# Moments of a layer normalisation: two accumulating ACT passes in place of VectorE's statistics

## The edit

The row moments of the first normalisation are made by ACT, at the same part 8.5. A first pass of eight Identity activations, one for each tile, accumulates minus the mean; a second of eight Square activations with that as bias accumulates the sum of squared deviations. What they write elementwise goes to the first half of `v_dt`, and is not read. The scale 1/D is applied in the Ln that follows, and the shift becomes a plain product. The second normalisation's moments stay on VectorE.

```diff
-        stat = sb("stat", [P, TT, 6], F32)
-        mv = sb("mv", [P, TT, 2], F32)
+        less_mean = sb("less_mean", [P, TT], F32)
+        spread = sb("spread", [P, TT], F32)
...
+        unread = v_dt[:, 0, :].rearrange("p (t d) -> p t d", d=D)
...
+            def centre(n):
+
+                act.wait_ge(s_x, 16 * (n + 1))
+                for t in range(TT):
+                    last = act.activation(unread[:, t, :], x_sb[:, t, :], ACT.Identity, scale=-1.0 / D,
+                                          accum_out=less_mean[:, t:t + 1])
+                last.then_inc(s_stat, 1)
+                apart(act)
+                act.wait_ge(s_stat, n + 1)
+                for t in range(TT):
+                    last = act.activation(unread[:, t, :], x_sb[:, t, :], ACT.Square, bias=less_mean[:, t:t + 1],
+                                          accum_out=spread[:, t:t + 1])
+                last.then_inc(s_mv, 1)
+
-            def inverse_std(n, var, r, s_var, s_ln, s_done):
+            def inverse_std(n, var, scale, r, s_var, s_ln, s_done):
                 act.wait_ge(s_var, n + 1)
-                act.activation(r[:, :], var[:, :, 1], ACT.Ln, bias=eps[:, 0:1]).then_inc(s_ln, 1)
+                act.activation(r[:, :], var, ACT.Ln, scale=scale, bias=eps[:, 0:1]).then_inc(s_ln, 1)
...
             def early_part(j, k):
+                if k == 8.5:
+                    centre(j)
                 if k == 9.5:
-                    inverse_std(j, mv, rstd, s_mv, s_lnv, s_rstd)
+                    inverse_std(j, spread[:, :], 1.0 / D, rstd, s_mv, s_lnv, s_rstd)
...
+            early_part(0, 8.5)
             early_part(0, 9.5)
             for part in PARTS:
                 prepare_part(0, part, Banks(0, 0, 0, 0, [PREPARE]))
                 if part == 8:
+                    early_part(1, 8.5)
                     early_part(1, 9.5)
...
             def early_part(j, k):
-                if k == 8.5:
-                    dve.wait_ge(s_x, 16 * (j + 1))
-                    moments(j, x_sb, stat, mv, s_stat, s_mv)
                 if k == 11.5:
-                    shifts(j, mv, rstd, shift, s_rstd, s_shift)
+                    dve.wait_ge(s_rstd, j + 1)
+                    dve.tensor_tensor(shift[:, :], less_mean[:, :], rstd[:, :], ALU.mult).then_inc(s_shift, 1)
```

More of the change, by code:

```diff
@@ L766, in finish_part @@
                 if k == 9.5:
-                    inverse_std(f, mv2, rstd2, s_mv2, s_lnv2, s_rstd2)
+                    inverse_std(f, mv2[:, :, 1], 1.0, rstd2, s_mv2, s_lnv2, s_rstd2)
                 if k == 11:
```

## The program it belongs to

```python
h = _layernorm(x, axis=-1) * (1 + ca) + sa          # the first normalisation; x is 16 x 512 x 128
x = x + ga * _L0_attn_ref(h, ...)                   # projections, causal convolution, state scan, gate, projection
h = _layernorm(x, axis=-1) * (1 + cb) + sb          # the second normalisation
x = x + gb * _L0_ffn_ref(h, ...)                    # routing to one of 8 experts, expert layers

def _layernorm(x, axis=-1, eps=1e-05):
    m = jnp.mean(x, axis=axis, keepdims=True)
    v = jnp.var(x, axis=axis, keepdims=True)
    return (x - m) / jnp.sqrt(v + eps)
```

## Baseline

| | before |
|---|---|
| time, median of 3 (lowest to highest) | 1100.95 us (1098.36 to 1102.02) |
| the profiled execution, its time and its span | 1098.08 us, 1096.3 us |
| VectorE (DVE) busy | 925.4 us, 84% |
| TensorE (PE) busy | 823.6 us, 75% |
| GpSimd (POOL) busy | 747.2 us, 68% |
| ACT busy | 637.2 us, 58% |

### One profiled run, no edit

How to read it: one execution, slowest core, us unless ns; L and a number is a source line. 1 busy time by engine, 2 the same in 40 slices (tenths; PEclk the granted TensorE clock), 3 DMA queues, 4 the chain that set the end, 5 groups by cost and what they waited for, 6 DMA issues and landing times.

```text
span 1096.3 us, 21276 instructions
## 1 busy us (share of the span) xinstructions
PE 823.6 (75%) x6943; PEld 734.4 (67%) x6964; DVE 925.4 (84%) x1328; ACT 637.2 (58%) x877; POOL 747.2 (68%) x410
## 2 busy tenths in 40 slices
PE   3378788877978697778777877787767663699995
PEld 1266677676767576667666766676656562699995
DVE  2599899879987998899789978997899884488885
ACT  4777586757684768565856585658544412233331
POOL 2098697667885888687768776877678534166665
PEclk9689889879996998899889988998898875799998
DMA  2640660078128512960297028802850358444442
GB/s 64 218 110 1 167 170 20 24 168 184 35 73 209 136 48 66 209 145 29 73 187 160 29 74 185 161 29 76 208 119 29 87 177 230 114 131 139 128 141 63
DMA packets 97198, 126.40 MB, mean 115 GB/s; under 512 B 17584, under 2 KB 74240, under 8 KB 97152
## 3 DMA queue, kind: packets, MB, share of 16 engines
q1 hardware_dynamic: 90176, 107.67, 41.0%
q0 software_dynamic: 6400, 17.34, 4.3%
q10 hardware_dynamic: 576, 0.79, 0.2%
HBM read 96.15 MB, written 25.42 MB: 111 GB/s over the span
## 4 chain that ended last, share of the span: by engine, by line
PE 27%; DVE 20%; issue 14%; ACT 8%; DMA 3%; SPq 2%; DVEq 2%; POOL 2%; ACTq 0%; POOLq 0%
DVE h L1058 12%; PE y L1342 8%; PE drive L1322 6%; ACT decay L634 3%; PE y L1429 2%; PE drive L1416 2%; DVE dt L905 2%; PE side L1217 1%; DMA uz<-x 1%; PE side L1301 1%; DMA decay<-sorted_d 1%; PE side L1261 1%; DVE e_dt L897 1%; SPq L491 1%; POOL sorted_d L559 1%
## 5 line engine op out<-in xcount | busy, mean ns | idle before, releaser
L580 POOL TENSOR_TENSOR h<-h,c_rep 128x1024 f32<-128x1024 f32 x250 | 586.5, 2348 | 235.9 <-DVE h L1058 232.1
L1058 DVE TENSOR_TENSOR_SCAN h<-decay,drive 128x512 f32<-128x512 f32 x512 | 588.3, 1200 | 69.8 <-PE drive L1322 61.8
L634 ACT ACTIVATE decay<-dt,a_neg 128x1024 f32<-128x1024 bf16 x256 | 278.1, 1144 | 132.8 <-DVE h L1058 132.6
L1322 PE MATMUL drive<-diag,duT 128*128 128x128 bf16 x2048 | 267.5, 286 | 94.5 <-DVE h L1058 93.9
L1342 PE MATMUL y<-ident_f,h 128*128 128x128 f32 x2048 | 304.2, 297 | 30.7 <-ACT y_sb L763 28.4
L1322 PEld LDWEIGHTS drive<-diag,duT 128*128 128x128 bf16 x2048 | 209.1, 113 | 137.4 <-DVE h L1058 97.0
L1342 PEld LDWEIGHTS y<-ident_f,h 128*128 128x128 f32 x2048 | 262.2, 157 | 34.4 <-ACT y_sb L763 20.7
L596 POOL DMA_INDIRECT out<-h2T,ids x72 | 90.3, 1254 | 67.4 <-DVE h2T L1158 50.6
L836 ACT ACTIVATE uz<-drive 128x512 f32<-128x512 f32 x72 | 43.0, 598 | 85.6 <-PE drive L1416 85.3
L1416 PE MATMUL drive<-decay,c_rep 128*128 128x128 f32 x576 | 70.1, 282 | 0.7 <-ACT decay L827 0.7
L1416 PEld LDWEIGHTS drive<-decay,c_rep 128*128 128x128 f32 x576 | 68.5, 198 | 1.1 <-ACT decay L827 1.1
(11 more groups left out here) (152 smaller groups left out, 837.5 us busy)
## 6 DMA issues: line engine op xcount, KB each, us to landing
c_rep<-c_rows_d SPq DMA_DIRECT2D x64, 512.0 KB, 10.8
diag<-diag_d SPq DMA_DIRECT2D x112, 256.0 KB, 12.2
decay<-sorted_d SPq DMA_DIRECT2D x72, 128.0 KB
decay<-sorted_d SPq DMA_DIRECT2D x72, 64.5 KB
x_sb<-x_in SPq DMA_DIRECT2D x9, 512.0 KB, 3.7
diag_d<-h SPq DMA_DIRECT2D x16, 256.0 KB, 11.9
x<-x_in SPq DMA_DIRECT2D x8, 512.0 KB, 17.6
h<-x SPq DMA_DIRECT2D x7, 512.0 KB, 4.0
```

The source lines that it names most:

```text
L580: pool.tensor_tensor(hk, hk, c_rep[:, pair, :, b * SEQ:(b + 1) * SEQ], ALU.mult).then_inc(s_hc, 1)
L634: last = act.activation(decay[:, DECAY_SLOT[k], s, :], dt[:, half, :], ACT.Exp, scale=a_neg[:, half, 2 * pair + s:2 * pair + s + 1])
L1058: last = dve.tensor_tensor_scan(h[:, k % H_RING, s, t0], decay[:, DECAY_SLOT[k], s, t0], pairs[:, :, s], 0.0, ALU.mult, ALU.add)
L1322: last = pe.matmul(drive[:, b, n * 2 * BLK:(n + 1) * 2 * BLK], duT[:, half, b * BLK_B + n, :], diag[:, pair, :, b * BLK_B + n, :], start=T ...
```

## A guess before measuring

The prediction took ACT's queue ahead of the copy of y as the bound at parts 8 to 10. Turns 53 us, start-up 5 and 4 us make 62 us, less 4: 1101 + 58 = 1159 us, 8 times in 10 between 1140 and 1184 us.

## Measured

New time over old: 1.0407, so slower.

| | before | after |
|---|---|---|
| time, median (lowest to highest) | 1101.34 us (1098.36 to 1102.02, 4 runs) | 1147.66 us (1140.59 to 1150.41, 4 runs) |
| ratio to before, 95% interval | | 1.0407 [1.0363, 1.0452] |
| the profiled execution, its span | 1096.3 us | 1148.4 us |
| VectorE busy | 925.4 us | 906.4 us |
| ACT busy | 637.2 us | 686.8 us |

The account below looks back on a forecast made before the run.

Parts of the forecast that it names:

- Which engine sets the pace at parts 8 to 10: At these parts of a turn the ACT queue, not VectorE; TensorE waits 4.16 us, VectorE's next scan 3.68 us.
- VectorE's relief is worth nothing: 2.3 us per turn leave VectorE just ahead of scans ending in 3.68 us idle; it only reaches the wait earlier.
- The passes cost 7.6 us a block: Sixteen ACT activations ahead of the copy of y: 6.4 us plus 1.2 us; seven blocks in the turns, 53 us.
- The start-up costs 9 us: Ahead of the turns: first block's moments some 5 us more, second block behind the gates perhaps 4 us.
- ACT's later gaps give 4 us back: ACT's later idle gaps take back 4 us of the 62 us added.
- The way to a faster kernel: ACT's later idle gaps swallow the passes, VectorE's 16 us return in full: 1085 us; faster by over 0.3%: 0.03.

## Afterwards

### Why the prediction was right, and where a size was off

The main cause: the 16 activations per row block were put into ACT's queue where ACT set the pace, ahead of its copy of y. TensorE, which works in order, cannot go on with its sums until that copy is made, and VectorE's scans then lack drives. In one turn, read instruction by instruction, the copy came 13.01 us after ACT's table load in place of 7.39 us, later by exactly the 5.62 us of the passes. TensorE's waits for it in the seven turns grew from 24.9 to 69.6 us together. VectorE's waits for drives grew from 61.8 to 115.1 us over the kernel, and the profiled span from 1096.3 to 1148.4 us. With the passes left out of the turns the kernel took 1109.78 us (1105.5 to 1117.12), so in the turns they cost some 38 us of the 46 us. With the same passes moved from part 8.5 of the turn to its part 13, where ACT had a gap of 7.2 us, it took 1116.89 us; moved just behind the copy, at part 10, 1123.11 us. Place, not amount, made most of the price.

Point by point, against the predicted 1159 us (1140 to 1184 us) and the measured 1147.66 us:

- *Which engine sets the pace at parts 8 to 10*: ACT, as forecast. It was read from rows of before: ACT without idle time from the table load up to the copy of y (not through all the gate activations, as was said: the last of them had 1.11 us of idle time ahead), TensorE 4.16 us idle for it and the next scan 3.68 us idle for TensorE. Over the whole kernel ACT was only 58% busy and VectorE 84%, and those shares would have pointed the other way.
- *VectorE's relief is worth nothing*: right. With VectorE's moments put back beside ACT's the kernel took 1144.46 us, no slower than without them, and its waits for drives were 18 us shorter. The saved work had become waiting.
- *The passes cost 7.6 us a block*: this term was mis-sized; they take 5.62 us. The forecast took 0.40 us for each of the sixteen from the normalisation's activations, called that the least, 6.4 us, and added 1.2 us for accumulator outputs and the wait between the passes. The first part was too dear. The normalisation's activations take 478 ns each and read a scale and a bias for each partition, [128,1] operands; the first pass's read none and take 293 ns, the second's read one and take 386 ns. The eight of the normalisation overlap by some 0.09 us, 3.19 us in all; without accumulators and with the same overlap the passes would take an estimated 8 x (0.20 + 0.29) = 3.9 us. The second part was about right: the passes' activations do not overlap, each step takes 0.29 or 0.39 us, so that 5.62 - 3.9 = 1.7 us are left for the sixteen reads of the accumulator and the wait. Page ScalarE: Activation LUTs of the Trainium skill, section What ACT_TABLE_LOAD costs, gives 186 ns plus 0.833 ns per element, and some 93 ns more for each scale or bias read from a [128,1] operand. For 128 elements that is an estimated 293, 386 and 479 ns with none, one and two such operands, and the traces agree: 293, 386 and 478 ns. In the turns the forecast had 53 us; the runs give some 38 us, and 7 x 5.62 = 39 us.
- *The start-up costs 9 us*: right in the sum, with luck in its halves: the first block was forecast at 5 us and cost 3.4 us, the second at perhaps 4 us, a guess, and cost 6.1 us. The cast of the projection ahead of the turns starts at 42.91 us in place of 33.44 us, 9.5 us later, and the kernel with the passes left out of the turns was 9.1 us over before, which agrees as far as the spread of its runs lets one tell.
- *ACT's later gaps give 4 us back*: not borne out as a separate effect. 9.5 us of start-up and 7 x 5.62 = 39.3 us make 48.8 us, against 46.3 us measured, a difference smaller than the 10 us spread of the changed kernel's runs.
- *The way to a faster kernel*, the passes swallowed by gaps and 16 us of relief returned: neither half came at part 8.5. The passes were largely swallowed where a gap was chosen for them, at part 13, but the relief did not show in the time of any run.

### What to carry to other kernels

Before work is moved to the engine with the lower busy share, read which wait ends last at the very place where it will stand: an engine idle 42% of the time can be the one everybody waits for just there. In an in-order queue the question is what stands behind the new work; a few parts later the same instructions cost 30.8 us less. And take the price of an activation from rows with the same count of per-partition scale and bias operands.

### What the runs showed of the hardware

An activation that accumulates shows as two rows, the activation and a read of the accumulator of 187 ns, which starts some 0.09 us before the activation ends. Without accumulator two neighbours overlap: eight activations of 0.478 us took 3.19 us in the normalisation, and two decays of 1.14 us took 2.19 us. In the passes they do not: the steps of 0.29 and 0.39 us are the lengths of the activations alone. From these rows an accumulator costs an estimated 0.09 us per activation, the lost overlap, and not the 0.19 us of its row.

TensorE's granted clock did not stay low for longer behind the longer wait. The windows of the kernel before right behind its 4.16 us wait (us, then busy time and count of PE, PEld, DVE, ACT, POOL, then the granted clock, DMA share and GB/s):

```profile
529.00:532.00 3.00, 2.90 (x18) 2.85 (x19) 0.04 (x1) 2.61 (x4) 2.68 (x3) 0.50 0.40 142
532.00:536.00 4.00, 4.00 (x54) 3.64 (x53) 2.85 (x5) 1.64 (x6) 2.49 (x2) 0.50 0.00 0
536.00:540.00 4.00, 4.00 (x27) 3.02 (x27) 2.44 (x3) 3.71 (x9) 2.50 (x2) 0.73 0.16 46
```

and of the kernel after, during its 8.00 us wait and behind it:

```profile
566.00:573.50 7.50, 0.00 (x0) 0.00 (x0) 1.92 (x2) 7.43 (x26) 7.01 (x5) 0.73 0.21 79
573.50:576.00 2.50, 2.46 (x15) 2.40 (x16) 0.00 (x0) 2.50 (x3) 0.92 (x1) 0.50 0.06 13
576.00:580.00 4.00, 4.00 (x65) 3.64 (x63) 3.54 (x5) 1.67 (x6) 1.17 (x1) 0.95 0.00 0
```

In both TensorE had stood idle before the clock was at 0.50, the 1.2 GHz level, when it began again: eight sums took 1.97 us at that level and 1.05 us at full clock. Before the change it stayed there through 536 us, 7 us after the wait ended; after the change it was mostly back at the higher level from 576 us on, 2.5 us after the wait ended. That is one turn: windows behind the first copy of y in all seven have the clock at the lower level for some 3 to 9 us, before as after the change. Over the whole span the mean granted clock was lower after the change, 0.862 against 0.882; the longer waits themselves, with TensorE idle at 0.50 in their later part, are some of that. What the clock as a whole adds to the 46 us, no run here separates.
